# Starting the edge sort before the weights are folded, with part of the list's columns on ScalarE

**Profiler page.** One profiled execution on the slowest core, in us unless ns is written; L12 is line 12 of the kernel. 1 busy time (PEld: TensorE's weight loads), 2 busy tenths in 40 slices (PEclk: granted clock), 3 DMA queues, 4 the chain that ended last, 5 costly groups with the idle time before them and its releaser, 6 DMA issues. The chain is left out here.

```text
span 3747.5 us, 37706 instructions
## 1 busy us (share of the span) xinstructions
PE 2907.6 (78%) x11677; PEld 1991.5 (53%) x11677; DVE 2080.1 (56%) x4927; ACT 899.7 (24%) x1497; POOL 2000.3 (53%) x2034
## 2 busy tenths in 40 slices
PE   2765699999999958865396856888897899999421
PEld 2444465566555536645285645776654455666211
DVE  3886666666667412578824972654462441255364
ACT  0100222222222212222231112222332332222221
POOL 0511677777776437745583238834576641023486
PEclk7988899999999978877676557999998999999755
DMA  3000010011000012312342227664565765234443
GB/s 126 10 1 13 17 23 21 21 24 23 20 22 17 14 46 75 86 52 67 106 111 51 58 68 220 185 191 132 154 151 166 208 185 145 80 106 124 122 123 89
DMA packets 303166, 323.61 MB, mean 86 GB/s; under 512 B 99697, under 2 KB 254360, under 8 KB 302378
## 3 DMA queue, kind: packets, MB, share of 16 engines
q0 software_dynamic: 117120, 115.20, 12.6%
q1 hardware_dynamic: 111832, 124.56, 12.2%
q10 hardware_dynamic: 74060, 81.94, 7.4%
HBM read 197.20 MB, written 123.30 MB: 86 GB/s over the span
## 5 line engine op out<-in xcount | busy, mean ns | idle before, releaser
L55 PE MATMUL l_ring<-l_owT,k_W 128*128 128x500 f32 x640 | 275.0, 588 | 11.1 <-DVE l_owT L2168 11.1
L304 PE MATMUL dense_ring<-dense_g,k_W 128*128 128x500 f32 x640 | 271.5, 582 | 0.0
L2154 DVE TENSOR_TENSOR_SCAN l_agg<-l_seg,l_carry,l_ring 128x500 f32<-128x500 bf16 x140 | 167.0, 1241 | 144.7 <-PE l_ring L1995 135.7
L1995 PE MATMUL l_ring<-k_ident,l_ms 125*128 125x125 f32 x560 | 88.8, 313 | 199.7 <-DVE l_ms L2141 193.6
L1916 POOL DMA_INDIRECT l_ow<-X,l_io x160 | 205.1, 1282 | 50.2 <-issue 35.3
L55 PEld LDWEIGHTS l_ring<-l_owT,k_W 128*128 128x128 f32 x640 | 121.4, 192 | 151.5 <-issue 139.5
L304 PEld LDWEIGHTS dense_ring<-dense_g,k_W 128*128 128x128 f32 x640 | 121.6, 190 | 139.0 <-issue 138.0
L1995 PEld LDWEIGHTS l_ring<-k_ident,l_ms 125*128 125x128 f32 x560 | 75.2, 163 | 219.6 <-DVE l_ms L2141 203.5
L370 ACT ACTIVATE dense_g<-dense_ring,k_b 128x500 f32<-128x500 f32 x160 | 108.2, 676 | 344.9 <-PE dense_ring L304 344.6
L2078 ACT ACTIVATE l_owT<-l_ring 128x500 f32<-128x500 f32 x180 | 94.7, 585 | 383.1 <-PE l_ring L1983 378.9
L1983 PE MATMUL l_ring<-k_ident,l_ow 125*128 125x125 f32 x880 | 122.8, 290 | 74.1 <-DMA l_ow<-X,l_io 72.1
(11 more groups left out here) (440 smaller groups left out, 7269.5 us busy)
## 6 DMA issues: line engine op xcount, KB each, us to landing
X<-l_y ACTq DMA_DIRECT2D x40, 448.0 KB
H<-l_y ACTq DMA_DIRECT2D x40, 448.0 KB
l_ow<-H SPq DMA_DIRECT2D x40, 448.0 KB
G<-l_y ACTq DMA_DIRECT2D x20, 896.0 KB
l_ow<-G SPq DMA_DIRECT2D x20, 896.0 KB
l_own<-X SPq DMA_DIRECT2D x20, 448.0 KB
X2s<-l_ow SPq DMA_DIRECT2D x20, 448.0 KB
l_res<-X2s SPq DMA_DIRECT2D x20, 448.0 KB
```

The lines of the kernel that those rows point to most:

```text
L55: mm = e.matmul(out, w[:, k, m * P:(m + 1) * P], xT[:, k, :], start=first and k == 0, stop=last and k == blocks - 1)
L304: mm = e.matmul(ring[:, slot[n], 0:C], wt[:, k, m * P:(m + 1) * P], xin[:, k, :], start=k == 0, stop=k == nb - 1)
L1995: mm = e.transpose(bank((n, "m", b))[:, j * R:(j + 1) * R], rows(ms[q % 3], n)[:, j, b * P:(b + 1) * P], K["ident"][0:R, 0:R])
L2154: e.tensor_tensor_scan(a[:, b, :], sg[:, c * C:(c + 1) * C], bank((n, "m", b))[:, 0:C], carry[:, b:b + 1], ALU.mult, ALU.add).then_inc(s_e ...
```

**Timings so far.**

| | us |
|---|---|
| time, median of 3 runs (lowest to highest) | 3747.87 (3736.67 to 3752.77) |
| the profiled execution's own time; its span | 3749.31; 3747.5 |
| busy: TensorE; VectorE; GpSimd; ScalarE | 2907.6; 2080.1; 2000.3; 899.7 |
| loads of weights issued, from 0.81 to | 24.99 |
| folding, from its first load's issue to the sort's first load's issue | 32.60 to 57.36 |
| VectorE busy in the 100 us from 100 to 200 (the lookup steps) | 90.19 |
| GpSimd idle between its last gather in the sort and the power of the degrees | 31.13 |
| TensorE's granted clock: mean of the span; from 55 to 85; from 200 to 300 | 0.853; 0.50; 0.86 |
| last store of the sort issued (list), and first VectorE work in `dense` | 343.76; 365.27 |

**Task.**

```python
edge_index = jnp.stack([src, dst])
x = _layernorm(x + _L0_gnn_ref(x, edge_index, ...))                 # attention by 4 heads, gelu, layer norm
x = _layernorm(x + _L1_gnn_ref(x, edge_index, edge_attr_64, ...))   # attention by 8 heads with edge features
x = _layernorm(x + _L2_gnn_ref(x, ..., edge_index))                 # h = x @ W_in + b_in, then 3 times:
    # agg = segment_sum(h[src], dst) / max(deg, 1); h = relu(agg @ W_agg[l] + h @ W_self[l] + b_hid[l])
x = _layernorm(x + _L3_gnn_ref(x, edge_index, ...))                 # 3 GCN layers, norm = dinv[src] * dinv[dst]
```

**Modification.** The constants' tiles are still made first, but their loads are issued by the sort's own program on the same queue, behind the loads of the edges; the sort waits for them at its end. The folding follows the sort and takes its inputs from there. The source words are put in order before the destination words. The list's place numbers are computed before the words, and of each turn's 10 list columns ScalarE makes 4, as relu(node - node * |count - uh|), beside the 6 of VectorE. The first turn of the list now waits for all the words' matmuls.

```diff
-def load_constants(nc, K, A):
+def constants(K, A):
...
+    return mats, cols, rows
+
+
+def load_weights(e, K, A, W, mats, cols, rows):
+
+    for n, m in rows.items():
+        e.dma_start(K[n][:, :], m.unsqueeze(0).broadcast_to([R, m.shape[0]])).then_inc(W["s_row"], 16)
+    for n, m in cols.items():
+        e.dma_start(K[n][:, :], m.rearrange("(k p) -> p k", p=P),
+                    allow_slow_non_contiguous=True).then_inc(W["s_col"], 16)
+    e.dma_start(W["Win"][:], A["L2_gnn_W_in"].rearrange("(k p) n -> p k n", p=P)).then_inc(W["s_win"], 16)
+    e.dma_start(W["rowS"][:], A["L2_gnn_b_hid"][0].unsqueeze(0).broadcast_to([R, D])).then_inc(W["s_ld"], 16)
+    e.dma_start(W["We"][:], A["L1_gnn_W_e"]).then_inc(W["s_ld"], 16)
+    for n in ("src", "dst", "edge"):
+        row = A[f"L1_gnn_att_{n}"].rearrange("h c -> (h c)").unsqueeze(0)
+        e.dma_start(W[n][:], row.broadcast_to([P, D])).then_inc(W["s_ld"], 16)
+    for n, m in mats.items():
+        e.dma_start(K[n][:, :, :], m.rearrange("(k p) n -> p k n", p=P)).then_inc(W["s_mat"], 16)
+
+
+def weights_there(e, W, mats, cols, rows):
+
+    e.wait_ge(W["s_row"], 16 * len(rows))
+    e.wait_ge(W["s_col"], 16 * len(cols))
+    e.wait_ge(W["s_win"], 16)
+    e.wait_ge(W["s_ld"], 80)
+    e.wait_ge(W["s_mat"], 16 * len(mats))
 
...
-def prepare(nc, K, A, S):
+def prepare(nc, K, A, S, W, tables):
...
-    W0, W1 = 9, 7
+    W0, W1, OWN_WORDS = 9, 7, 6
...
             e.wait_ge(s_tab, 1)
             e.dma_start(S["tab"].rearrange("(p a) w -> p a w", p=R), tabS[:]).then_inc(s_tabD, 16)
             e.wait_ge(s_zero, 1)
...
             e.drain().then_inc(s_zero, 1)
+            e.affine_select(out=K["ident"][:, :], in_=K["ident"][:, :], compare_op=ALU.not_equal, fill=1.0,
+                            base=0, pattern=[[-1, P]], channel_multiplier=1)
+            e.drain().then_inc(s_ident, 1)
             e.iota(count[:], pattern=[[1, LO]], base=0, channel_multiplier=0, allow_small_or_imprecise_dtypes=True)
...
@@ -659,6 +672,7 @@
 
         @block.tensor
         def _(e):
+            e.wait_ge(s_ident, 1)
             e.wait_ge(s_inF, 1)
             for i in range(2):
                 mm = e.transpose(pL[0:R, 0, i * TILES:(i + 1) * TILES], inF[:, i, :], K["ident"][0:TILES, 0:TILES])
@@ -702,9 +716,9 @@
                     counted(t + 1)
                 if t + 2 < TILES:
                     turned_hi(t + 2)
-            for i in range(2):
+            for a, i in enumerate((1, 0)):
                 for q in range(4):
-                    e.wait_ge(s_word, 4 * i + q + 1)
+                    e.wait_ge(s_word, 4 * a + q + 1)
                     for k in range(QT):
                         mm = e.matmul(acc[i], ohRl[q % 2][:, k, :], word[q % 2][:, k, 0:(W0, W1)[i], :],
                                       start=q == 0 and k == 0, stop=q == 3 and k == QT - 1)
@@ -712,6 +726,8 @@
             for q in range(16):
                 e.wait_ge(s_word, 8 + q + 1)
                 for k in range(QT):
+                    if k == OWN_WORDS:
+                        e.wait_ge(s_lw, q + 1)
                     mm = e.matmul(pS[0:R, 0, 0:LO], ohRl[q % 2][:, k, :], lword[q % 2][:, k, :],
                                   start=q == 0 and k == 0, stop=q == 15 and k == QT - 1)
                 mm.then_inc(s_used, 1)
@@ -733,6 +749,21 @@
                     e.wait_ge(s_look, t - 1)
                 e.activation(hs[t % 2][:].rearrange("p a b -> p (a b)"), pH[0:R, t % 2, 0:2 * R], ACT.Copy)\
                     .then_inc(s_hs, 1)
+            e.wait_ge(s_lp, 1)
+            for q in range(16):
+                if q < 2:
+                    e.wait_ge(s_used, 8)
+                else:
+                    e.wait_ge(s_used, 8 + q - 1)
+                for k in range(OWN_WORDS, QT):
+                    c = q * QT + k
+                    e.activation(apart[k - OWN_WORDS][:], count[:, :], ACT.Abs, bias=uhn[:, c:c + 1])
+                e.drain()
+                for k in range(OWN_WORDS, QT):
+                    c = q * QT + k
+                    e.activation(lword[q % 2][:, k, :], apart[k - OWN_WORDS][:], ACT.Relu, bias=node[:, c:c + 1],
+                                 scale=noden[:, c:c + 1])
+                e.drain().then_inc(s_lw, 1)
 
         @block.vector
@@ -828,6 +859,22 @@
                                            in1=ohLo[0][:, t, :], op0=ALU.mult, op1=ALU.mult,
                                            accum_out=gotD[:, w, t:t + 1])
                 e.drain().then_inc(s_found, 1)
+            e.tensor_scalar(place[:], aloneTo[:], off[:, 2:3], -1.0, ALU.add, ALU.add)
+            e.drain()
+            e.tensor_scalar(uh[:], place[:], 1.0 / R, -(R - 1) / (2.0 * R), ALU.mult, ALU.add)
+            e.drain()
+            e.tensor_scalar(uh[:], uh[:], MAGIC, None, ALU.add)
+            e.drain()
+            e.tensor_scalar(uh[:], uh[:], MAGIC, None, ALU.subtract)
+            e.drain()
+            e.scalar_tensor_tensor(out=ul[:], in0=uh[:], scalar=-float(R), in1=place[:], op0=ALU.mult, op1=ALU.add)
+            e.drain()
+            e.scalar_tensor_tensor(out=ul[:], in0=ul[:], scalar=1.0, in1=alone[:], op0=ALU.add, op1=ALU.mult)
+            e.drain()
+            e.tensor_scalar(ul[:], ul[:], -1.0, None, ALU.add)
+            e.tensor_scalar(uhn[:], uh[:], -1.0, None, ALU.mult)
+            e.tensor_scalar(noden[:], node[:], -1.0, None, ALU.mult)
+            e.drain().then_inc(s_lp, 1)
             e.tensor_tensor(rank[:], first[:], tie[:], ALU.add)
             e.wait_ge(s_got, 16 * TILES)
             e.tensor_scalar(deg[:, 0, :], gotS[:, :, 2], 1.0, None, ALU.add)
@@ -867,47 +914,36 @@
             e.scalar_tensor_tensor(out=rl[:], in0=rh[:], scalar=-float(R), in1=rank[:], op0=ALU.mult, op1=ALU.add)
             e.scalar_tensor_tensor(out=pay[1][:, :, 5], in0=drop[:], scalar=float(FAR), in1=key[:, 1, :],
                                    op0=ALU.mult, op1=ALU.add)
-            e.wait_ge(s_dinv, 1)
-            e.tensor_tensor(pay[0][:, :, 6], dinv[:, 0, :], dinv[:, 1, :], ALU.mult)
-            e.tensor_tensor(deg[:, 0, :], dinv[:, 1, :], dinv[:, 1, :], ALU.mult)
-            e.drain()
-            e.tensor_tensor(pay[0][:, :, 7], deg[:, 0, :], notlast[:, 0, :], ALU.max)
-            e.drain()
-            for i, width in enumerate((W0, W1)):
-                if i:
+            e.drain()
+            for a, i in enumerate((1, 0)):
+                width = (W0, W1)[i]
+                if i == 0:
+                    e.wait_ge(s_dinv, 1)
+                    e.tensor_tensor(pay[0][:, :, 6], dinv[:, 0, :], dinv[:, 1, :], ALU.mult)
+                    e.tensor_tensor(deg[:, 0, :], dinv[:, 1, :], dinv[:, 1, :], ALU.mult)
                     e.drain()
+                    e.tensor_tensor(pay[0][:, :, 7], deg[:, 0, :], notlast[:, 0, :], ALU.max)
                 e.tensor_tensor(ohRh[:], count[:, 0:TILES].unsqueeze(1).broadcast_to([R, TILES, TILES]),
                                 rh[:, i, :].unsqueeze(2).broadcast_to([R, TILES, TILES]), ALU.is_equal)
                 e.drain()
                 for q in range(4):
                     here = slice(q * QT, (q + 1) * QT)
-                    if 4 * i + q >= 2:
-                        e.wait_ge(s_used, 4 * i + q - 1)
+                    if 4 * a + q >= 2:
+                        e.wait_ge(s_used, 4 * a + q - 1)
                     e.tensor_tensor(ohRl[q % 2], count[:, 0:R].unsqueeze(1).broadcast_to([R, QT, R]),
                                     rl[:, i, here].unsqueeze(2).broadcast_to([R, QT, R]), ALU.is_equal)
                     e.tensor_tensor(word[q % 2][:, :, 0:width, :],
                                     ohRh[:, here, :].unsqueeze(2).broadcast_to([R, QT, width, TILES]),
                                     pay[i][:, here, :].unsqueeze(3).broadcast_to([R, QT, width, TILES]), ALU.mult)
                     e.drain().then_inc(s_word, 1)
-            e.tensor_scalar(place[:], aloneTo[:], off[:, 2:3], -1.0, ALU.add, ALU.add)
-            e.drain()
-            e.tensor_scalar(uh[:], place[:], 1.0 / R, -(R - 1) / (2.0 * R), ALU.mult, ALU.add)
-            e.drain()
-            e.tensor_scalar(uh[:], uh[:], MAGIC, None, ALU.add)
-            e.drain()
-            e.tensor_scalar(uh[:], uh[:], MAGIC, None, ALU.subtract)
-            e.drain()
-            e.scalar_tensor_tensor(out=ul[:], in0=uh[:], scalar=-float(R), in1=place[:], op0=ALU.mult, op1=ALU.add)
-            e.drain()
-            e.scalar_tensor_tensor(out=ul[:], in0=ul[:], scalar=1.0, in1=alone[:], op0=ALU.add, op1=ALU.mult)
-            e.drain()
-            e.tensor_scalar(ul[:], ul[:], -1.0, None, ALU.add)
-            e.drain()
             for q in range(16):
-                e.wait_ge(s_used, 8 + q - 1)
+                if q < 2:
+                    e.wait_ge(s_used, 8)
+                else:
+                    e.wait_ge(s_used, 8 + q - 1)
```

(59 more changed lines are left out.)

**After the run.** The kernel now needs 1.6% less time.

The changed kernel takes 3686.45 us (median of 4, 3675.34 to 3695.49), the kernel before, with one more execution beside it, 3744.47 us (median of 4). The ratio is 0.984, with a 95% interval of 0.9817 to 0.9864, so 58 us are gone. The profiled executions have spans of 3747.5 and 3692.7 us.

The account below looks back on a forecast made before the run. VectorE was taken to set the sort's pace and TensorE to limit the later stages. 56.5 - 14 + 9 + 12 = 63 us were to go, from 3748 to 3685 us, between 3667 and 3706.

Parts of the forecast that it names:

- earlier start of the sort: Start of the kernel: the sort's first load, issued at 57.36 us, can go out below 1 us, taking off 56.5 us.
- 14 us of folding back: Between list and dense: the folding returns there, 14 us instead of 16.9, as VectorE's attention products run while TensorE folds.
- GpSimd's 31.1 idle us behind the gathers: In the sort: weights' loads delay the table's store and the gathers, but GpSimd had 31.1 us to spare; nothing counted.
- The words' order: In the words: sorting source words first hides VectorE's 9.20 us wait for the power, so 9 us go.
- The list's turn: In the list: with 6 of 10 columns on VectorE a turn takes 3.3 us, not 4.31; 16 turns save 16 us.
- its beginning: Start of the list: the first turn waits for TensorE's last words, about 4 us, leaving 12 us of the list's saving.
- The premise for ScalarE: In each list turn: eight ScalarE instructions, each below 380 ns, and two drains take about 3 us.
- The feared loss of clock: Later stages, limited by TensorE: a clock of 0.82 instead of 0.853 costs some 100 us, giving about 3785 us; slower: 0.02.

**Why the prediction was right, and where its sum was off.**

**The main cause is the earlier start of the sort.** The prediction took 56.5 us off the start and put 14 us of folding back. Measured are 56.55 us and, from the last stretch ahead of the dense stage, 14.23 us: 42.3 of the 58.15 us by which the dense stage begins earlier. With the stages alone put back into their old order, the gain over the kernel before shrank from 58 us (ratio 0.984) to 17 us by the medians (3731.9 against 3749.15 us; ratio 0.9942, interval 0.992 to 0.9963), and the dense stage began at 328.91 us instead of 288.26. With only the loads put ahead of the sort again, the sort began 35.38 us later and took up to the rank as long as with the loads beside it, 145.06 against 145.00 us. So the loads are 35.4 of the 42.3 us. The other 7 us come from the folding itself: its inputs are there when it starts, where 7.86 us passed before between its first load's issue and its first transpose, and the attention products, 4.65 us behind the matmuls before, run beside them (275.94 us, 1.91 us after the first transpose).

**Up to the words the loads cost the sort nothing, for the reason given.** The weights' loads queue ahead of the store of the table from which GpSimd gathers. The prediction counted nothing for this, because of GpSimd's 31.1 idle us behind the gathers. The loads used up most of it: the store of the table went out at 67.99 us, the first gather ran 76.55 us after the sort's first load instead of 48.35, and 6.33 idle us were left. The rank, ahead of which the gathered rows are wanted, came no later (145.00 us against 145.06 with the loads ahead). By these 6.33 us, an estimate, another 7 us of loads ahead of that store might have begun to cost. Behind the loads' end the words, the list and the folding took 4.3 us longer than with the loads ahead, at a lower clock of TensorE (0.50 in the first list turns against 1.00); whether the place of the loads has a part in that is open.

**The words' order was over-sized: 9 us predicted, 4.9 measured.** The step that failed is that I counted VectorE's wait of 9.20 us for GpSimd's power of the degrees, which did vanish, but not what the order changes behind it. With the destination words put first again, the dense stage began only 4.93 us later. The wide words, those sorted by destination, now come second. Between the two kinds TensorE is idle for 2.82 us, its granted clock is 0.79 in the 8 us behind, and VectorE waits 2.73 us; at the end the list waits 6.82 us for the wide words' last matmuls, where the narrow ones take 5.10 us.

**The list's turn was right, its beginning too cheap.** A turn with four of its ten columns on ScalarE was put at 3.3 us, and is 3.22 us for VectorE and 3.31 us for ScalarE (216.82 to 220.13 to 223.44 us). ScalarE so falls behind by 0.09 us a turn, to 1.16 us at the last (259.84 against 258.68 us), which TensorE does not feel, as it reads ScalarE's columns last (its 20 matmuls of the last turn still take 2.98 us). The premise for ScalarE was wrong: each of its eight instructions was taken to stay below 380 ns, and their means are 416 and 509 ns. They overlap, so that the four with one operand per partition take 1.39 us and the four with two 1.75 us, near the 3 us that the prediction gave the whole. The Trainium skill, page "ScalarE: Activation LUTs", section "What ACT_TABLE_LOAD costs", gives a base cost, 0.833 ns an element, about 93 ns for each such operand and as much for the overlap of neighbours; an estimate from it for 160 elements is 1.37 and 1.74 us, and the trace agrees. With all ten columns on VectorE the turn was 4.31 us again and the dense stage began 13.4 us later. But the wait of the first turn for all the words was put at 4 us and measured 6.82 us, behind which that turn has yet to be built. With the first turn waiting for its own buffer alone, the dense stage began 6.02 us earlier, at 282.24 us; about 3 us of that are the build, and the rest came with TensorE's clock, which stayed at 1.00 there.

**The sum.** Predicted were 63 us (42.5 from the order of the stages, 9 from the words, 12 from the list), measured are 58.15 us in the traces: 42.3 from the order of the stages, 4.9 from the words and the remaining 10.9 from the list. The point of 3685 us lies so near to 3686.45 us partly by luck: the sum was 5 us too large, and the median of the kernel before, with one more execution, was 3.5 us below the 3748 us that I started from.

**The feared loss of clock did not come.** The prediction's way to a slower end was a lower clock in the later stages. The mean granted clock was 0.860 after and 0.853 before, and the stretch behind the start of the dense stage took 3404.4 us after and 3401.1 before, where seven traces with the same code there lie between 3394.1 and 3415.3.

**What to carry to other kernels.**

Work that can begin with small inputs should start first, and bulk loads that nobody needs yet should run beside it; how much slack they may eat is read from the idle time ahead of the first consumer of whatever queues behind them. When two steps change places to hide a wait, also look at which of them now ends last, and what is idle at the seam. When whole times scatter by more than a part is worth, here 20 us against 5, read the parts at a mark in the trace that the unchanged rest starts from.

**What the runs showed of the hardware.**

Behind large loads of the same queue the issue of a load could take long. In the kernel before, the loads of weights took 0.3 to 2.2 us each to issue. Behind the two loads of the edges' rows (125 rows, 2441 KB each) the third load of weights took 24.86 us and the next one 10.65 us; with the loads of weights ahead of the edges, the same two took 0.34 and 0.43 us. What is full there no run shows. While those rows load, the DMA engines move 130 GB/s at 31% of their time; this is the kernel after from 2 to 40 us and, where the weights load, from 42 to 75 us (packets, MB, share of 16 engines):

```profile
q1 hardware_dynamic: 307, 4.94, 30.9%
...
q1 hardware_dynamic: 9469, 7.24, 72.3%
```

5 of 16 engines would be 31%. The Trainium skill, page "DMA: Bandwidth & Descriptors", section "Why a DMA increments its semaphore by 16 and not by 1", says that a transfer takes the largest number of engines, at most 16, that divides the outermost dimension of both its sides; for 125 rows that is 5, and the trace agrees.

TensorE's clock did not answer the same gap in the same way. After 3.2 idle us ahead of the list it was at 0.50 (1.2 of 2.4 GHz) in the changed kernel and with the destination words first, and at 1.00 in the two runs with the loads ahead of the sort (old order of the stages, and loads alone put ahead). After 4.32 idle us there, with all ten columns on VectorE, it was 0.69 over the next 5.5 us. After the 2.8 idle us between the words it was 0.79 to 0.81 over the next 8 to 9 us in all five traces with the source words first, and VectorE waited 2.73 us in each. The Trainium skill, page "TensorE: Matmul & The Clock Gate", Part 1, section "What's actually happening", says that the clock's turning point varies from run to run, because the chip's watch of activity does not restart with the kernel; the two outcomes of the 3.2 us gap agree with it.
